# Another order of the same instructions: the adjacency products stand between layer 3's attention tiles in a four-layer graph network kernel

## What was changed

No instruction is added or taken away; the bodies of all five engines are reordered. On TensorE, layer 3's scores and the value product of tile 1 move from the end of the body to the beginning of the next one, which by itself keeps their order. What changes the order on TensorE: `adj0(0)` and `adj0(1)` stand ahead of `query(2, 0)`, `adj0(2)` ahead of `attend(3, 1)` and `adj0(3)` ahead of `attend(3, 2)`, where before two of them stood ahead of `attend(3, 3)` and two after the second key product of layer 2; `out1(2)` and `out1(3)` stand together after the third query product of layer 3. ScalarE, VectorE, GpSimd and SyncE take the normalisation of the next group's rows (`relu0`, `stats(0)`, `root(0)`, `load_rows`) earlier in their order, in between layer 3's softmax steps; there `adj0_hi(0)` and `adj0_lo(0)` come ahead of `weights_hi(3, 2)` and `weights_lo(3, 2)`, and `result(0)` stays ahead of `weights_lo(3, 3)`.

```diff
@@ -290,72 +290,69 @@
...
+                if n:
+                    load_rows(gn, 0)
+                if b:
+                    turn_rows(2, gb, 0)
                 if n:
                     load_rows(gn, 1)
-                    load_rows(gn, 0)
-                if b:
-                    turn_rows(2, gb, 0)
-                if n:
-                    load_rows(gn, 3)
+                    load_rows(gn, 2)
...
@@ -554,34 +551,39 @@
 
                 b, a, p = gb is not None, ga is not None, gp is not None
                 if p:
+                    scores(3, gp, 0)
+                    scores(3, gp, 1)
+                    value(3, gp, 1)
+                    scores(3, gp, 2)
+                    scores(3, gp, 3)
                     value(3, gp, 2)
                     value(3, gp, 3)
+                if b:
+                    adj0(gb, 0)
+                    adj0(gb, 1)
                 if a:
                     query(2, ga, 0)
                 if p:
                     attend(3, gp, 0)
                 if a:
                     query(2, ga, 1)
+                if b:
+                    adj0(gb, 2)
                 if p:
                     attend(3, gp, 1)
                 if a:
                     query(2, ga, 2)
+                if b:
+                    adj0(gb, 3)
                 if p:
                     attend(3, gp, 2)
                 if a:
                     query(2, ga, 3)
-                if b:
-                    adj0(gb, 0)
-                    adj0(gb, 1)
                 if p:
                     attend(3, gp, 3)
                 if a:
                     key(2, ga, 0)
                     key(2, ga, 1)
-                if b:
-                    adj0(gb, 2)
-                    adj0(gb, 3)
-                if a:
                     key(2, ga, 2)
                     key(2, ga, 3)
                 if b:
@@ -631,25 +633,20 @@
                     value1(gb, 3)
                     out1(gb, 0)
                     out1(gb, 1)
-                    out1(gb, 2)
                 if a:
                     query(3, ga, 0)
-                if b:
-                    out1(gb, 3)
-                if a:
                     query(3, ga, 1)
                     query(3, ga, 2)
+                if b:
+                    out1(gb, 2)
+                    out1(gb, 3)
+                if a:
                     query(3, ga, 3)
                     key(3, ga, 0)
                     key(3, ga, 1)
                     key(3, ga, 2)
                     key(3, ga, 3)
                     value(3, ga, 0)
-                    scores(3, ga, 0)
-                    scores(3, ga, 1)
-                    value(3, ga, 1)
-                    scores(3, ga, 2)
-                    scores(3, ga, 3)
 
             for i in range(-1, GROUPS + 2):
                 body(*stages(i))
...
@@ -825,109 +824,105 @@
...
                 if is_group(gb, 0):
                     conv_flat("Q3")
                 if is_group(gn, 0):
                     conv_flat("W0")
-                if is_group(gb, 0):
-                    conv_flat("K3")
+                if a:
+                    key_hi(3, ga, 0)
+                if b:
+                    relu2(gb, 2)
+                    relu2(gb, 3)
+                if a:
+                    key_hi(3, ga, 1)
+                    key_hi(3, ga, 2)
+                    key_hi(3, ga, 3)
+                    value_hi(3, ga, 0)
+                    exp(3, ga, 0)
+                if n:
+                    relu0(gn, 0)
+                    relu0(gn, 1)
                 if a:
                     exp(3, ga, 1)
+                    weights_hi(3, ga, 0)
                     value_hi(3, ga, 1)
-                    weights_hi(3, ga, 0)
                     value_hi(3, ga, 2)
                     weights_hi(3, ga, 1)
                     exp(3, ga, 2)
-                    value_hi(3, ga, 3)
-                    exp(3, ga, 3)
-                    weights_hi(3, ga, 2)
-                    weights_hi(3, ga, 3)
-                if n:
-                    relu0(gn, 0)
-                if b:
-                    query_hi(2, gb, 0)
-                    query_hi(2, gb, 1)
-                    query_hi(2, gb, 2)
-                if n:
-                    relu0(gn, 1)
-                if is_group(gb, 0):
-                    conv_flat("V3")
-                if n:
-                    relu0(gn, 2)
-                if b:
-                    query_hi(2, gb, 3)
                 if n:
                     adj0_hi(gn, 0)
+                    relu0(gn, 2)
+                if a:
+                    value_hi(3, ga, 3)
+                    weights_hi(3, ga, 2)
+                    exp(3, ga, 3)
+                    weights_hi(3, ga, 3)
+                if b:
+                    query_hi(2, gb, 0)
+                if n:
                     relu0(gn, 3)
-                if b:
+                    adj0_hi(gn, 1)
+                if b:
+                    query_hi(2, gb, 1)
+                if is_group(gb, 0):
+                    conv_flat("K3")
+                if b:
+                    query_hi(2, gb, 2)
+                    query_hi(2, gb, 3)
                     key_hi(2, gb, 0)
-                if n:
-                    adj0_hi(gn, 1)
-                if b:
-                    key_hi(2, gb, 1)
                 if n:
                     adj0_hi(gn, 2)
                     adj0_hi(gn, 3)
-                if b:
-                    key_hi(2, gb, 2)
-                    key_hi(2, gb, 3)
-                    exp(2, gb, 0)
+                if is_group(gb, 0):
+                    conv_flat("V3")
 
             for i in range(-1, GROUPS + 2):
                 body(*stages(i))
...
@@ -1169,93 +1164,98 @@
             def body(gn, gb, ga, gp):
 
                 n, b, a, p = gn is not None, gb is not None, ga is not None, gp is not None
-                if b:
-                    mean(0, gb, 2)
-                    stats(0, gb, 3)
+                if p:
+                    value_lo(3, gp, 3)
+                    result(gp, 0)
+                if is_group(gb, 0):
+                    conv_flat("W0")
+                if p:
+                    weights_lo(3, gp, 3)
+                if a:
+                    query_lo(2, ga, 0)
                 if p:
                     result(gp, 1)
-                if b:
-                    mean(0, gb, 3)
+                if a:
+                    query_lo(2, ga, 1)
+                    query_lo(2, ga, 2)
+                    query_lo(2, ga, 3)
+                    key_lo(2, ga, 0)
+                if b:
+                    adj0_lo(gb, 1)
                 if p:
                     result(gp, 2)
-                if a:
-                    query_lo(2, ga, 1)
+                if b:
+                    adj0_lo(gb, 2)
...
@@ -1263,144 +1263,146 @@
...
+                if b:
+                    mean(2, gb, 2)
+                    stats(2, gb, 3)
+                if a:
                     query_lo(3, ga, 3)
-                if b:
-                    stats(2, gb, 3)
-                if a:
                     key_lo(3, ga, 0)
+                if b:
+                    mean(2, gb, 3)
+                if a:
                     key_lo(3, ga, 1)
+                if n:
+                    mean(0, gn, 0)
+                    stats(0, gn, 1)
+                    mean(0, gn, 1)
+                if a:
                     key_lo(3, ga, 2)
-                if b:
-                    mean(2, gb, 3)
-                if a:
                     key_lo(3, ga, 3)
-                if is_group(gb, 0):
-                    scale_biases()
+                if n:
+                    stats(0, gn, 2)
                 if a:
                     scores(3, ga, 0)
                     softmax_max(3, ga, 0)
                     scores(3, ga, 1)
                     value_lo(3, ga, 0)
+                if n:
+                    mean(0, gn, 2)
+                if a:
                     softmax_max(3, ga, 1)
                     softmax_sum(3, ga, 0)
                     softmax_inv(3, ga, 0)
                     scores(3, ga, 2)
-                if is_group(gb, 0):
-                    conv_flat("P2")
-                if a:
-                    softmax_max(3, ga, 2)
                     softmax_sum(3, ga, 1)
                     softmax_inv(3, ga, 1)
                     weights_lo(3, ga, 0)
+                    value_lo(3, ga, 1)
+                    softmax_max(3, ga, 2)
                     scores(3, ga, 3)
-                    softmax_max(3, ga, 3)
-                    value_lo(3, ga, 1)
                     weights_lo(3, ga, 1)
                     softmax_sum(3, ga, 2)
                     softmax_inv(3, ga, 2)
+                if is_group(gb, 0):
+                    scale_biases()
+                if a:
+                    softmax_max(3, ga, 3)
+                if n:
+                    stats(0, gn, 3)
+                if is_group(gb, 0):
+                    conv_flat("P2")
+                if n:
```

(135 more changed lines are left out.)

232 lines of the change are left out of this document (73 added, 159 removed).

## What the kernel has to compute

```python
# x: (128, 64, 512) float32, adj: (64, 64)
h = relu(layernorm(x)); x = x + norm_adj @ (h @ W0) + b0                    # layer 0
h = relu(layernorm(x)); q, k, v = h @ Wq.T, h @ Wk.T, h @ Wv.T              # layer 1
rel = adj.T * (q @ k.T); x = x + (rel / norm(rel, axis=2)) @ v
h = relu(layernorm(x)); o = attention(h @ w_qkv, 8 heads, mask adj) @ w_proj + b_proj
x = x + o + layernorm(o) * gamma + beta                                     # layer 2
h = relu(layernorm(x)); x = x + attention(h @ Wq + bq, h @ Wk + bk, h @ Wv + bv, 8 heads, mask adj)   # layer 3
```

## Where the time went without the edit

| | before |
|---|---|
| time, median of 3 (lowest to highest) | 2193.06 us (2191.01 to 2194.11) |
| the profiled execution's own time | 2197.01 us |
| its span | 2195.1 us |
| PE busy | 2047.1 us, 93% |
| DVE busy | 1531.6 us, 70% |
| POOL busy | 1142.7 us, 52% |
| ACT busy | 977.3 us, 45% |
| mean granted TensorE clock | 0.984 |

### Profiler output for the unedited kernel

One profiled execution on the slowest core, in us unless ns is written; L12 is line 12 of the kernel. 1 busy time (PEld: TensorE's weight loads), 2 busy tenths in 40 slices (PEclk: granted clock), 3 DMA queues, 4 the chain that ended last, 5 costly groups with the idle time before them and its releaser, 6 DMA issues.

```text
span 2195.1 us, 39697 instructions
## 1 busy us (share of the span) xinstructions
PE 2047.1 (93%) x15473; PEld 1073.8 (49%) x15473; DVE 1531.6 (70%) x2699; ACT 977.3 (45%) x1521; POOL 1142.7 (52%) x1565
## 2 busy tenths in 40 slices
PE   6699999999999999999999999999999999999957
PEld 3354545455454545545545454545545445454433
DVE  5676776767667776776767677676776766677664
ACT  3444445354444535445354444535444453444422
POOL 5264655536455563645646465553645646464442
PEclk9899999999999999999999999999999999999988
DMA  4532344344344432444344234533434344334433
GB/s 145 167 59 56 69 79 87 62 72 85 63 68 78 93 63 58 78 75 80 63 81 84 54 68 87 88 58 65 84 65 78 70 81 82 55 69 70 77 58 58
DMA packets 497403, 166.48 MB, mean 76 GB/s; under 512 B 474560, under 2 KB 474560, under 8 KB 497216
## 3 DMA queue, kind: packets, MB, share of 16 engines
q1 hardware_dynamic: 497216, 163.94, 39.5%
HBM read 29.66 MB, written 16.78 MB: 21 GB/s over the span
## 4 chain that ended last, share of the span: by engine, by line
PE 64%; DVE 12%; DMA 8%; POOL 5%; ACT 4%; issue 4%; SPq 3%; POOLq 0%; DVEq 0%; ACTq 0%
PE bank_p L373 34%; PE bank_b L373 20%; DMA pt<-prow 4%; DMA ht<-h 3%; PE bank_b L420 3%; PE bank_z L523 2%; PE bank_b L461 2%; PE bank_z L543 2%; DVE row_sum L1121 2%; POOL h L1490 2%; SPq L259 2%; DVE work L1112 1%; DVE row_max L1117 1%; DVE bn L997 1%; DVE prow L1133 1%
## 5 line engine op out<-in xcount | busy, mean ns | idle before, releaser
L373 PE MATMUL bank_p<-ht,Q_hi 128*128 128x512 f16 x1024 | 308.6, 383 | 36.6 <-DMA ht<-h 36.6
L373 PE MATMUL bank_p<-V_hi,ht 128*128 128x512 f16 x1024 | 317.7, 379 | 0.0
L1431 POOL TENSOR_SCALAR var_eps<-mean_var 128x1 f32<-128x1 f32 x320 | 84.8, 265 | 446.6 <-DVE mean_var L1002 437.2
L373 PE MATMUL bank_p<-ht,K_hi 128*128 128x512 f16 x1024 | 304.6, 379 | 0.0
L1449 POOL TENSOR_TENSOR work<-work,row_max 128x512 f32<-128x512 f32 x128 | 141.0, 1106 | 221.7 <-DVE row_max L1117 221.7
L1434 POOL TENSOR_TENSOR rstd<-var_eps,neg_half 128x1 f32<-128x1 f32 x320 | 205.0, 641 | 26.6
L373 PE MATMUL bank_p<-ht,Q_lo 128*128 128x512 f16 x512 | 196.0, 383 | 0.0
L373 PE MATMUL bank_p<-ht,K_lo 128*128 128x512 f16 x512 | 194.0, 379 | 0.0
L373 PE MATMUL bank_p<-V_lo,ht 128*128 128x512 f16 x512 | 194.0, 379 | 0.0
L373 PE MATMUL bank_p<-P_hi,ht 128*128 128x512 f16 x512 | 161.1, 387 | 15.6 <-DVE ht L1015 15.6
L373 PEld LDWEIGHTS bank_p<-ht,Q_hi 128*128 128x128 f16 x1024 | 97.7, 99 | 150.0 <-issue 42.6
(11 more groups left out here) (148 smaller groups left out, 4857.7 us busy)
## 6 DMA issues: line engine op xcount, KB each, us to landing
x_in<-in_x_dram SPq DMA_DIRECT2D x64, 256.0 KB, 2.8
out_dram<-x_late SPq DMA_DIRECT2D x64, 256.0 KB, 2.7
ht<-h SPq DMA_TRANSPOSE x192, 3.1
pt<-prow SPq DMA_TRANSPOSE x192, 4.4
x_mid<-in_L_gnn_weight_dram SPq DMA_DIRECT2D x1, 1024.0 KB, 5.8
work<-in_L_gnn_Wk_dram SPq DMA_DIRECT2D x1, 1024.0 KB, 9.0
x_late<-in_L_gnn_Wq_dram SPq DMA_DIRECT2D x1, 1024.0 KB, 11.0
x_mid<-in_L_gnn_Wv_dram SPq DMA_DIRECT2D x1, 1024.0 KB, 5.7
```

The lines of the kernel that those rows point to most:

```text
L373: mm = pe.matmul(dst, lhs[a], rhs[b], start=(n == 0), stop=(n == 3 * len(pairs) - 1))
L1431: pool.tensor_scalar(var_eps[:, L, t:t + 1], mean_var[:, L, t, 1:2], LN_EPS, None, ALU.add)\
```

## Forecast, written ahead of the run

The prediction took TensorE to bound the kernel and summed 2193 us, less 27 saved at layer 3's attention tiles, plus 11 of new small waits, to 2177 us, with a range of 2154 to 2206 us.

## Measured

| | before | after |
|---|---|---|
| time, median | 2193.59 us (2191.01 to 2195.24) | 2137.28 us (2134.96 to 2141.31) |
| span of the profiled execution | 2195.1 us | 2136.8 us |
| PE busy | 2047.1 us | 2040.4 us |
| PE idle | 148.0 us | 96.4 us |

The instructions are the same (39697), and 51.6 of the 58.3 us of span are idle time of TensorE that went. (PE busy fell by 6.7 us without any work taken away; the modelled end of a matmul lies inside the gap behind it, so a gap that goes takes some "busy" time with it.)

What follows compares the result with a forecast made beforehand.

Steps and rivals of the forecast that it cites:

- TensorE bounds the kernel, only its idle time can move.: TensorE works 129.53 of 135 us, no other engine passes 96; only its idle time, about 5.5 us a group, can move.
- Adjacency products as cover save 27 us at layer 3's tiles.: Ahead of layer 3's attention tiles: products moved earlier hide the weights' way, saving three fifths of 45.8 us, 27 us.
- Layer 2's 19.7 us has the same neighbours as before and stays.: At layer 2's attention tiles: TensorE's 19.7 us of waits keep the same neighbours and were taken as unchanged.
- New small waits cost 11 us.: Each group: adjacency products need normalised rows earlier, and first one's halves precede third tile's weights; 11 us, 0.7 a group.

## Afterwards

### Why the prediction had the direction and a third of the size

The main cause of the measured outcome: TensorE bounded the kernel and was kept waiting in two places of each group, at layer 3's attention tiles for the transposing transfers of their softmax weights, and at layer 2's last attention tile and the output projection behind it, and the new order shortens both waits. From one product's start to the next, layer 3's place gave back 24.3 us and layer 2's 22.0 us of the 58.3 us of span.

- **"TensorE bounds the kernel, only its idle time can move."** Right. Its idle time fell from 148.0 to 96.4 us, and in a stretch of a group's length it works 134.35 of 135 us where it was 129.53.
- **"Adjacency products as cover save 27 us at layer 3's tiles."** Of the 45.8 us that TensorE waited at these tiles, 27 were taken as saved, since other products would stand ahead of the waits. Right in kind, and in size too: 24.3 us. That the size came so near is partly luck, for three fifths of the 45.8 was a choice and not worked out, and 11.5 of the 45.8 us stood in the last group, for which no adjacency product is left. It wasn't that the weights come sooner: their last step ends 0.5 to 0.9 us later than before. The test was run with every transposing transfer replaced by plain copies of the same bytes, cut so that a tile of layer 3's weights keeps the queue about as long as before. There, putting the adjacency products back cost 32.5 us (2170.22 against 2137.76 us), and leaving two of the four ahead of the first tile but none between the tiles cost 18.6 us (2156.35 us). The reason is a pace. In the kernel before, each of the first three tiles started 0.09 us after its weights had landed, in all 16 groups, and the four tiles' weights landed 4.13, 4.25 and 3.66 us apart in the mean. The two transposes of a tile keep the queue 3.6 us in the mean, and the low half of a tile's weights ends at least 1.44 us after the weights of the tile two before it have landed, since their buffer is free only then; which of the two counts for more wasn't separated. TensorE alone would have asked every 3.3 us (2.59 us for a query product and 0.70 us for a tile, each to the start of the next). An adjacency product of 0.89 us between them brings that to 4.2 us. With quicker copies (a tile of weights keeps the queue 1.3 us) the old order kept 9.4 of the 45.8 us and took 2145.45 instead of 2198.14 us. The Trainium skill says in "DMA: Bandwidth & Descriptors", section "Rules for kernel authors", to issue a transfer early, compute, and wait for it late; by that rule, the trace agrees: the same transfers, as long on the queue as before, cost 24.3 us less at layer 3 with other work ahead of their waits.
- **"Layer 2's 19.7 us has the same neighbours as before and stays."** These are TensorE's waits at layer 2's attention tiles, put down as unchanged. This is the step that failed, and the largest part of the miss. On TensorE the neighbours are the same; the waits hang on ScalarE and on the queue of SyncE, whose orders changed too. Layer 2's attention and output projection gave back 22.0 us. The 19.7 us ahead of the attention tiles became 12.0 us (4.3 and 7.7), and the 15.6 us ahead of the output projection, of which the prediction didn't speak, became 4.2 us. Before, layer 1's first row tiles were turned late, their transposes stood between those of layer 2's weights on the queue, and ScalarE, waiting for one of them, read the third attention tile 1.70 us after it was done; now it is 0.05 us. In the old order with plain copies for the transposes, turning these rows early on ScalarE, GpSimd and SyncE alone took 2176.59 to 2163.45 us, with the orders of VectorE and TensorE old. That a wait keeps its neighbours on the engine that waits says nothing when another engine's order makes it.
- **"New small waits cost 11 us."** Wrong: only the value products got slower, by 1.0 us in all. The adjacency products' rows were ready in every group but the first two, where TensorE waited 20.0 us for them instead of 6.0; there another wait of 18.2 us went.
- **The start** was not in the sum: 8.2 us less ahead of layer 3's first tile. 3.5 us of them are TensorE's first wait, which came out 3.5 us apart in two runs of one kernel too; the rest is the change's, as far as two traces can tell. **Layer 1's output products** were not either: two of them no longer follow one another at once with the accumulator of the older one unread, which is 0.28 us a group and 4.2 us in all. Both are read from the two traces and were not tried alone.
- **The sum again:** 16 us were forecast and 58.3 us of span went. The 42 us between them are 22.0 at layer 2, 10 of the 11 us of new waits that didn't come, 8.2 at the start, 4.2 at layer 1's output products and 0.7 in the last group, less 2.7 us that layer 3 fell short of its 27.
- **Not settled:** with the plain copies cut as said, the two orders are 39 us apart and not 56. Layer 3's part was nearly there (21.8 of 24.3 us), layer 2's by half (10.2 of 22.0 us), since its waits were smaller to begin with (6.8 instead of 15.6 us at the output projection); a row tile's copy keeps the queue only 0.59 us where its transpose kept it 1.23. With these copies, turning the rows early gave 13.1 us of time, 10.9 us of them at layer 2, so it explains all that the new order gave there. That it is worth layer 2's whole 22.0 us with transposing transfers is argued from the traces.

### What to carry to other kernels

Where the engine that bounds the kernel is fed by a chain of transfers, compare two paces, how often the chain delivers and how often the engine asks, and put work that needs none of it between the consumers, not only ahead of the first. When an order changes on several engines, go through every wait of the bounding engine and ask which engine or queue ends it; what stands next to it on its own engine doesn't decide it. On an engine that takes its work in order, an instruction that waits for a late transfer makes late all that stands behind it, however ready.

### What the runs showed of the hardware

- A transposing transfer keeps SyncE's queue much longer than a plain copy of the same bytes: 1874 ns against 594 ns (medians) for the 256 KB of half a tile of layer 3's weights, and a stretch of a group's length kept the DMA engines busy 0.42 of the time with transposes and 0.33 with copies. The first line is of the kernel before, the second of the old order with quicker copies:

```profile
L264 SPq DMA_TRANSPOSE pt<-prow x128: 1241/1874/2532, 224.6 to 2185.6; - x128
```

```profile
L265 SPq DMA_DIRECT2D pt<-prow x128: 593/594/1925, 222.4 to 2135.1; - x128
```

- From issue to landing the difference is smaller, 4.4 against 3.5 us for a weight tile's transfer. The 256 KB in 1.87 us on the queue are 140 GB/s. The Trainium skill gives 261 GB/s for a transpose with a non-contiguous middle dimension, and more for a contiguous one ("DMA: Bandwidth & Descriptors", section "Latency and other measured facts"). For these transfers, counted by their time on the queue, the trace doesn't agree: they reach little more than half of the lower figure. Which of the two cases they are was not tried.
- A plain copy of the same bytes keeps the queue longer when it is cut into more runs: 256 KB in 1024 runs of 256 bytes took 0.66 us in the mean, in 3072 runs of 128 and 64 bytes 1.75 us.
